# Attention and a routed feed-forward layer on one core: one-hots of token ranks in one f16 operation, other split and order of the products behind them

## The edit

Ranks are written as f16 (`rank16`), and one operation compares a constant with them for all eight groups at once (`own_hot`, group innermost). A rank of 128 and more has no one in `own_hot`, so `own_token` and `own` go. The late tiles get a one-hot of their own (`late_hot`) from the rank within its tile. ScalarE makes four of the eight float32 home products instead of six. Three dummies stand behind each home product but the last. GpSimd subtracts for the softmax (`zd`). Layer 1 of tile 1 runs ahead of layer 2 of tile 0, and both late products run together.

```diff
-        ACT_HOME, DVE_HOME, HOME_ORDER = (0, 1, 2, 3, 4, 5), (6, 7), (0, 1, 6, 2, 7, 3, 4, 5)
+        ACT_HOME, DVE_HOME, HOME_ORDER = (0, 1, 2, 3), (4, 5, 6, 7), (4, 0, 5, 1, 6, 2, 7, 3)
...
-        WARM_START, WARM_CTX, WARM_WQ, WARM_ROUTER, WARM_RANK, WARM_OWN, WARM_HOME = 28, 9, 5, 80, 28, 6, 8
+        WARM_START, WARM_CTX, WARM_WQ, WARM_ROUTER, WARM_RANK, WARM_OWN, WARM_HOT, WARM_HOME, WARM_TURN = 28, 9, 5, 80, 22, 2, 3, 10, 5
... GpSimd
+            pool.wait_ge(top_ready, T)
+            pool.tensor_tensor(zd[:, :, :], top[:, :, :], top[:, :, 0].unsqueeze(2).to_broadcast([P, T, 8]),
+                               ALU.subtract).then_inc(zd_ready, 1)
...
-            pool.wait_ge(lo_ready, 1)
-            for t in range(T - POOL_HOT, T):
-                ins = pool.tensor_scalar(lo_hot[:, t, :], lo_iota[:, :], lo[:, t:t + 1], None, ALU.is_equal)
-            ins.then_inc(pool_hot_ready, 1)
... ScalarE
             for t in ACT_HOME:
-                act.mul(home_hot[:, t, :], lo_hot[:, t, :], own[:, t, 0:1]).then_inc(act_home_ready, 1)
+                act.mul(home_hot[:, t, :], own_hot[:, :, t], chosen_first[:, t:t + 1]).then_inc(act_home_ready, 1)
             def step_and_next(j):
-                if j == 0:
-                    relu_half(0)
-                    copy_xsT(1)
-                elif j + 1 < T:
+                if j + 1 < T:
                     copy_xsT(j + 1)
                     relu_half(j)
... VectorE
-                rtok_at = step(dve.tensor_reduce(rtok[:, :], r3[:, :, :], AX_X, ALU.add))
-            settled(rtok_at)
-            dve.tensor_single_scalar(lo[:, :], rtok[:, :], P - 1, ALU.bitwise_and).then_inc(lo_ready, 1)
-            dve.wait_ge(chosen_token_ready, 1)
-            dve.scalar_tensor_tensor(out=own_token[:, :, :], in0=over_e(rtok[:, :], S), scalar=float(P), in1=chosen_token[:, :, :],
-                                     op0=ALU.is_lt, op1=ALU.mult).then_inc(own_token_ready, 1)
-            dve.wait_ge(lo_ready, 1)
-            for t in range(T - POOL_HOT):
-                ins = dve.tensor_scalar(lo_hot[:, t, :], lo_iota[:, :], lo[:, t:t + 1], None, ALU.is_equal)
-            ins.then_inc(dve_hot_ready, 1)
+                rank_at = step(dve.tensor_reduce(rank16[:, :], r3[:, :, :], AX_X, ALU.add))
+            settled(rank_at)
+            dve.tensor_tensor(own_hot[:, :, :], slot_iota[:, :, :], over_t(rank16[:, :], P), ALU.is_equal).then_inc(own_hot_ready, 1)
+            def home_products(part):
+                for t in part:
+                    dve.tensor_scalar(home_hot[:, t, :], own_hot[:, :, t], chosen_first[:, t:t + 1], None, ALU.mult).then_inc(
+                        dve_home_ready, 1)
+            home_products(DVE_HOME[:2])
             dve.wait_ge(own_ps, 1)
             dve.tensor_scalar(src_row[:, 0:S], own_slot, -1.0, 0.0, ALU.add, ALU.max).then_inc(src_ready, 1)
+            home_products(DVE_HOME[2:])
             dve.wait_ge(parts_ready, 1)
...
             def late_hits():
-                settled(moved_at)
-                tile_at = step(...)        
-                hit_at = step(...)
                 settled(hit_at)
                 dve.tensor_tensor(hit_token[:, :, :], ...).then_inc(hit_token_ready, 1)
+                dve.tensor_tensor(hit_scale[:, :, :, :], ...).then_inc(hit_scale_ready, 1)
...
                 if j == 0:
                     scale_rows(1)
                     relu_half(0)
-                    late_rows()
                 elif j == 1:
                     scale_rows(2)
+                    late_rows()
+                    relu_half(1)
                     late_goals()
+                    late_table()
                     dve.wait_ge(xsT_ps, 2)
                     scale_rows(3)
-                    relu_half(1)
-                    late_table()
...
             dve.wait_ge(b2_loaded, 16)
+            late_hot_rows()
             home_rows()
             add_b2(0)
             late_hits()
... TensorE
                     ins = pe.matmul(home_bank, home_hot[:, t, :], rows[:, t // I, t % I, 0:EXT + 1],
                                     start=t == HOME_ORDER[0], stop=t == HOME_ORDER[-1])
+                    if t != HOME_ORDER[-1]:
+                        keep_warm(WARM_HOT, bank[0])
...
                 if j == 0:
                     turn_x(0)
+                    keep_warm(WARM_TURN, bank[0])
                     layer1(0)
+                    turn_x(1)
+                elif j == 1:
+                    layer1(1)
                     late_slots()
+                    turn_x(2)
                     layer2(0)
-                    late_scales()
-                elif j == 1:
-                    turn_x(2)
-                    layer1(1)
```

More of the change, by code:

```diff
@@ L85, in xattn_moe_kernel @@
         half = sb("half", [P, I])
-        lo_iota = sb("lo_iota", [P, P], F16)
+        slot_iota = sb("slot_iota", [P, P, T], F16)
         e_iota = sb("e_iota", [P, E])
@@ L125, in xattn_moe_kernel @@
         moved = sb("moved", [P, T])
-        chosen_token, own_token = sb("chosen_token", [P, T, S], F16), sb("own_token", [P, T, S], F16)
-        own, own_scale = sb("own", [P, T, S]), sb("own_scale", [P, T, 3, S], BF16)
+        chosen_token, chosen_first = sb("chosen_token", [P, T, S], F16), sb("chosen_first", [P, T])
+        rank16, lo16 = sb("rank16", [P, T], F16), sb("lo16", [P, T], F16)
+        own_hot, late_hot = sb("own_hot", [P, P, T], F16), sb("late_hot", [P, P, T], F16)
+        own_scale = sb("own_scale", [P, T, 3, S], BF16)
         hit, hit_token = sb("hit", [P, T, T]), sb("hit_token", [P, T, T], F16)
@@ L131, in xattn_moe_kernel @@
         slot_scale = sb("slot_scale", [P, J])
-        lo_hot = sb("lo_hot", [P, T, P], F16)
         src_row, dst_row = sb("src_row", [P, J], U32), sb("dst_row", [P, J], U32)
@@ L167, in xattn_moe_kernel @@
         pick_ready, weight_ready, esum_ready = sem("pick_ready"), sem("weight_ready"), sem("esum_ready")
-        lo_ready, dve_hot_ready, pool_hot_ready = sem("lo_ready"), sem("dve_hot_ready"), sem("pool_hot_ready")
+        top_ready, own_hot_ready, chosen_first_ready = sem("top_ready"), sem("own_hot_ready"), sem("chosen_first_ready")
         chosen_ready, rank_ps, chosen_token_ready, scale_ready, parts_ready = (sem(n) for n in (
@@ L171, in xattn_moe_kernel @@
         rows_stored = sem("rows_stored")
[L172 to L175, removed]
+        own_ps, own_scale_ready, own_scale_ps = (sem(n) for n in ("own_ps", "own_scale_ready", "own_scale_ps"))
+        hit_token_ready, hit_scale_ready, late_ps = (sem(n) for n in ("hit_token_ready", "hit_scale_ready", "late_ps"))
         src_ready, dst_ready, table_ready = sem("src_ready"), sem("dst_ready"), sem("table_ready")
         late_src_ready = sem("late_src_ready")
-        own_ready, act_home_ready, dve_home_ready, home_ps = (sem(n) for n in (
-            "own_ready", "act_home_ready", "dve_home_ready", "home_ps"))
+        act_home_ready, dve_home_ready, home_ps = (sem(n) for n in ("act_home_ready", "dve_home_ready", "home_ps"))
         gathered = [sem(f"gathered{k}") for k in range(RING)]
@@ L228, in xattn_moe_kernel @@
         HALF = C // 2
-        POOL_HOT = 1
         def landed(j):
             return 16 * (j // RING + (1 if j % RING else 0))
-        ACT_HOME, DVE_HOME, HOME_ORDER = (0, 1, 2, 3, 4, 5), (6, 7), (0, 1, 6, 2, 7, 3, 4, 5)
+        ACT_HOME, DVE_HOME, HOME_ORDER = (0, 1, 2, 3), (4, 5, 6, 7), (4, 0, 5, 1, 6, 2, 7, 3)
         home_bank = bank[7][:, 0:EXT + 1]
@@ L328, in _ @@
             pool.memset(chosen[:, T, :], 0.0)
-            for tensor, pattern, base, step_p in ((lo_iota, [[1, P]], 0, 0), (e_iota, [[1, E]], 0, 0), (j_iota, [[1, T]], S, 0),
+            for tensor, pattern, base, step_p in ((slot_iota, [[1, P], [0, T]], 0, 0), (e_iota, [[1, E]], 0, 0), (j_iota, [[1, T]], S, 0),
                                                   (j_less_e, [[1, T], [-1, E]], S - 1, 0), (thr, [[P, T]], P, 0),
                                                   (token, [[SQ, B], [1, I]], 1, I)):
-                at = (tensor[:, :, :] if tensor is j_less_e else
+                at = (tensor[:, :, :] if tensor is j_less_e or tensor is slot_iota else
                       tensor[:, :].rearrange("p (b i) -> p b i", b=B) if tensor is token else tensor[:, :])
@@ L486, in relu_half @@
                                    bias=b1_of(j, e, c)).then_inc(act_h_ready, 1)
-            act.wait_ge(own_ready, 1)
-            act.wait_ge(dve_hot_ready, 1)
-            act.wait_ge(pool_hot_ready, 1)
+            act.wait_ge(chosen_first_ready, 1)
+            act.wait_ge(own_hot_ready, 1)
             for t in ACT_HOME:
-                act.mul(home_hot[:, t, :], lo_hot[:, t, :], own[:, t, 0:1]).then_inc(act_home_ready, 1)
+                act.mul(home_hot[:, t, :], own_hot[:, :, t], chosen_first[:, t:t + 1]).then_inc(act_home_ready, 1)
             def step_and_next(j):
-                if j == 0:
-                    relu_half(0)
-                    copy_xsT(1)
```

(91 more changed lines are left out.)

## What the kernel has to compute

```python
x = x + attention(layernorm(x), ctx)          # one head, width 128, softmax over 77 keys
f = layernorm(x)
scores = softmax(f @ gate_w + gate_b)         # 8 experts
topk_s, topk_i = top_k(scores, 2)
out = 0
for i in range(8):
    wi = weight of expert i for each token    # its score if chosen, else 0
    y = relu((f * wi) @ w1[i] + b1[i]) @ w2[i] + b2[i]
    out = where(wi > 0, y, out)
x = x + out
```

## The kernel as it stood

| | |
|---|---|
| time, median of three runs | 56.11 us (56.0 to 56.17) |
| time of the profiled execution | 56.02 us |
| its span in the profile | 54.3 us |
| TensorE busy | 45.9 us (85%) |
| VectorE busy | 33.9 us (62%) |
| ScalarE busy | 20.2 us (37%) |
| GpSimd busy | 28.0 us (52%) |
| granted TensorE clock, mean | 0.988 |

### One profiled run, no edit

How to read it: one execution, slowest core, us unless ns; L and a number is a source line. 1 busy time by engine, 2 the same in 40 slices (tenths; PEclk the granted TensorE clock), 3 DMA queues, 4 the chain that set the end, 5 groups by cost and what they waited for, 6 DMA issues and landing times.

```text
span 54.3 us, 1508 instructions
## 1 busy us (share of the span) xinstructions
PE 45.9 (85%) x477; PEld 43.4 (80%) x477; DVE 33.9 (62%) x184; ACT 20.2 (37%) x73; POOL 28.0 (52%) x55
## 2 busy tenths in 40 slices
PE   1999979999999997959978999999999999984000
PEld 1999768899999995949948999999999897973000
DVE  0009898446489699797973859996674576372000
ACT  4602446679366101009304363255145154500000
POOL 4700778000005901590966777477777775574720
PEclk9999999999999999999999999999999999999995
DMA  0399359999999969308522212237751221001110
GB/s 0 96 288 211 35 107 411 326 297 357 396 320 294 296 258 381 106 0 236 157 52 52 52 52 64 62 98 239 249 165 52 59 66 51 27 27 45 37 46 18
DMA packets 9290, 8.26 MB, mean 152 GB/s; under 512 B 1428, under 2 KB 7199, under 8 KB 9277
## 3 DMA queue, kind: packets, MB, share of 16 engines
q1 hardware_dynamic: 7784, 6.10, 37.5%
q0 software_dynamic: 608, 1.16, 8.3%
q10 hardware_dynamic: 885, 0.84, 4.5%
HBM read 6.22 MB, written 1.22 MB: 137 GB/s over the span
## 4 chain that ended last, share of the span: by engine, by line
PE 46%; DVE 16%; issue 10%; DVEq 7%; DMA 6%; POOL 4%; SPq 3%; ACT 2%; POOLq 0%; ACTq 0%
PE bank L1005 12%; PE bank L1039 9%; DMA bq_sb<-in_L_xattn_bq 6%; DVEq L210 5%; PE bank L890 4%; PE bank L979 4%; PE bank L931 4%; DVE lo_hot L695 2%; POOL out L370 2%; DVE top_at L646 2%; DVE hT L781 2%; POOL rstd L319 2%; PE bank L996 2%; PE bank L937 2%; PE bank L884 2%
## 5 line engine op out<-in xcount | busy, mean ns | idle before, releaser
L854 PE MATMUL bank<-ones_bf 128*128 128x128 bf16 x164 | 12.1, 239 | 1.2 <-POOL ones_bf L299 1.2
L854 PEld LDWEIGHTS bank<-ones_bf 128*128 128x128 bf16 x164 | 11.2, 109 | 1.2 <-POOL ones_bf L299 1.2
L370 POOL DMA_INDIRECT out<-y_sb,dst_row x10 | 9.9, 989 | 4.5 <-issue 2.4
L1039 PE MATMUL bank<-w_sb,hT 128*128 128x128 f32 (+1 forms) x80 | 10.9, 278 | 0.3
L365 POOL DMA_INDIRECT gat<-token_rows,src_row x9 | 8.9, 988 | 4.2 <-issue 2.1
L1039 PEld LDWEIGHTS bank<-w_sb,hT 128*128 128x128 f32 x80 | 9.8, 191 | 0.7 <-issue 0.7
L319 POOL TENSOR_TENSOR rstd<-varp,half 128x4 f32<-128x4 f32 x4 | 4.1, 1032 | 11.2 <-DVE varp L612 7.6
L781 DVE TENSOR_SCALAR hT<-bank,b1T 128x128 f32<-128x128 f32 x20 | 6.1, 344 | 3.8 <-PE bank L1005 3.1
L1005 PE MATMUL bank<-xsT,w_sb 128*128 128x128 f32 x56 | 7.3, 277 | 0.4 <-ACT xsT L479 0.4
L1005 PEld LDWEIGHTS bank<-xsT,w_sb 128*128 128x128 f32 x56 | 6.8, 192 | 0.5 <-ACT xsT L479 0.5
L485 ACT ACTIVATE hT<-bank,b1T 128x128 f32<-128x128 f32 x20 | 6.3, 367 | 2.4 <-PE bank L1005 1.5
(11 more groups left out here) (154 smaller groups left out, 71.8 us busy)
## 6 DMA issues: line engine op xcount, KB each, us to landing
w_sb<-in_L_ffn_w SPq DMA_DIRECT2D x9, 256.0 KB, 7.4
w_sb<-in_L_ffn_w SPq DMA_DIRECT2D x1, 1024.0 KB, 8.5
w_sb<-in_L_ffn_w SPq DMA_DIRECT2D x1, 768.0 KB, 5.0
w_more<-w_sb SPq DMA_DIRECT2D x3, 256.0 KB, 2.7
token_rows<-rows ACTq DMA_DIRECT2D x2, 276.0 KB, 5.0
x_sb<-in_x SPq DMA_DIRECT2D x2, 256.0 KB, 3.7
b_wide<-in_L_ffn_b SPq DMA_DIRECT2D x1, 512.0 KB, 8.1
out<-y_sb,dst_row POOLq DMA_INDIRECT x10, 2.5
```

The costliest lines, as they stand in the source:

```text
L370: pool.indirect_dma_start(out_dram, bass.IndirectOffsetOnAxis(dst_row[:, j:j + 1], 0), y_sb[:, j, :], None, bounds_check=N - 1, oob_is_err ...
L854: pe.matmul(to[:, 0:P], ones_bf[:, :], ones_bf[:, :], start=True, stop=True)
L1039: ins = pe.matmul(y_bank[j % 2][:, 0:D], hT[:, j % 2, c], w2_of(j, e, c), start=c == 0, stop=c == C - 1)
```

## On the chip

Slower: a run takes 4.4% more time than it did.

The changed kernel takes 58.62 us (median of six runs, 58.41 to 58.72) against 56.12 us before: ratio 1.0443, 95% interval 1.0421 to 1.0465, so 2.5 us slower. The profiled execution took 58.65 us, its span is 56.9 us against 54.3. TensorE's granted clock reads 1.00 of full speed from 22.9 to 36 us in both, and 90% or more in every fortieth of the span but the last.

What follows compares the result with a forecast made beforehand. A serial VectorE, TensorE and ScalarE chain from router to first expert tile bounds the kernel; TensorE is full from the third tile. Later xs +0.2, order +0.15, fourth xs 0.1: sum given as +0.4, so 56.5 us, range 55.9 to 57.2.

Steps and rivals of the forecast that it cites:

- VectorE's one-hots would be ready almost 1 us earlier: VectorE before the first expert tile: one f16 operation of 0.75 us replaces seven one-hots, which come near 23.3 us.
- f32 price of 1.25 us: VectorE's one-hot operation: 1024 elements at 1.07 ns each, from measured f32 operations; f16 was estimated quicker, at 0.75 us.
- the home products would end at 27.4 us: TensorE before the first xs: scale product, six home products and 15 dummies (0.9 us more) end near 27.4, as before.
- a scale product from 25.0: TensorE ahead of the home products: the scale product waits for four VectorE products and can start near 25.0.
- VectorE would come free with its second one-hot 0.2 us later than before: VectorE ahead of xs: starts 0.9 us earlier, adds tile_of, hit and a 0.75 us one-hot, free near 27.7; +0.2 us.
- the new order of the tiles costs 0.15 us net plus 0.1 for the fourth `xs`: TensorE after xs: a second copy wait shows, about +0.15 us net; the fourth xs behind VectorE's late table may add 0.1.
- the wait for an uncovered copy: TensorE at layer 1 of tile 1: a 0.36 us copy wait seen a second time, formerly hidden under layer 2.

## Afterwards

### Why the prediction had the side right and the size wrong

The forecast was 56.5 us, 0.4 slower, in a range of 55.9 to 57.2. The kernel took 58.62 us against 56.12, slower by 2.5 us. The main cause is what the change puts around its one-hot operation: a new order of the first tiles (0.71 us), dummies between the home products (0.69) and a larger constant (0.49). Undone together (the constant written after the first layer norm, no dummies between home products, the old order of the first tiles) they took 1.77 us off the time, to 56.85 us. With the second one-hot also put behind the first `xs` the kernel took 56.39 us, which can't be told from before in time.

**That VectorE's one-hots would be ready almost 1 us earlier: right, counted from the ranks.** The operation was sized at 0.75 us and took 0.69; from the start of the rank's sum (22.45 us before, 22.93 after) to the last one-hot it takes 0.95 us where before it took 1.81. The forecast's f32 price of 1.25 us for 1024 elements was about what f16 also costs once the rank operand is read with step 0 in its innermost dimension: 1.23 us with the one-hots laid out by group. The Trainium skill, "VectorE: DVE Perf Modes", section "What auto-detection actually checks", asks for every tensor to be 16-bit with step 1 or -1 for the double rate of an operation on two tensors; 0.69 against 1.23 us agrees, with the step counted in the innermost dimension, as the quick form too has a step of 0 further out.

**That the home products would end at 27.4 us: wrong, this step failed.** Counted from the ranks, as the times before are, they ended at 28.37 (28.85 us, less 0.48 by which the ranks came late). The step was too short by its own terms already: a scale product from 25.0, 0.20 us of it ahead of the home products as before, 1.65 us for the six products and 0.9 for 15 dummies make 27.75.

```profile
25.50 0.35 PE L986 MATMUL bank<-own_scale,lo_hot 128*128 128x21 bf16 x8
```

The line is from the timeline before. In the changed kernel the scale product took 0.67 us and stood 0.52 us ahead of the home products, 0.32 more, and the dummies cost 1.1 us (the six products and the dummies took from 26.09 to 28.85 us, and 1.65 us without the dummies). So TensorE, not VectorE, released `xs`, at 28.90.

**That VectorE would come free with its second one-hot 0.2 us later than before: right in kind, and its size by luck.** `moved`, the short operation ahead of that stretch, ended only 0.43 us earlier counted from the ranks and not 0.9, with four home products of VectorE ahead of it (0.59 + 0.57 us) instead of two (0.48). But the terms named, 0.9 us earlier and 1.14 for the three added operations, give 27.4 and not the 27.7 that was written, and this slip of 0.3 us made up for most of the 0.47: it was 27.81. This limit stood in the shadow of the home products: without the dummies the stretch from the ranks to `xs` was 5.28 us, against 5.97 with them and 5.00 before, and then the second one-hot ended last.

**That the new order of the tiles costs 0.15 us net plus 0.1 for the fourth `xs`: right in kind, too small by far.** With the old order alone put back, the stretch from the first `xs` to layer 1 of the fourth tile fell from 7.76 to 7.05 us. The forecast took the wait for an uncovered copy as 0.36 us, which is the idle time of the matmuls; the weight loads ahead of them waited 0.55 us in the same place before:

```profile
28.67 0.97 PEld L1005 LDWEIGHTS bank<-xsT,w_sb 128*128 128x128 f32 x8 [0.55 <-ACT xsT L479]
```

For the second such copy after the change it is 0.59 us, and ahead of the transposition that reads the fourth `xs` another 0.13, near the 0.1 named. The two make 0.72 us, the 0.71 that the old order gave back: no part of the wait was hidden elsewhere, and the net of 0.15 was mis-sized.

**What the forecast didn't see: a larger constant, and reads with a step.** GpSimd's iota grew to 1024 elements and 1.63 us and fell on the first layer norm, where one VectorE operation took 1675 ns instead of 340. From the start of that layer norm's scaling to the ranks the change took 16.05 us; with the constant written after it 15.55, as before (15.56): 0.49 us. The Trainium skill, "SBUF — State Buffer", section "Who interferes with whom", says that VectorE in one of its 2-port modes, which a `tensor_scalar` can enter, contends with GpSimd for a shared pair of ports, and that the first to issue holds the pair for its whole instruction while the other stands still. The trace agrees in order and length: the iota began at 8.32 us, the long normalisation at 8.36, and they took 1.63 us and 1675 ns. That the normalisation ran in such a mode is not shown.

The layout with the group innermost, which makes the one-hot operation quick, has every reader take each eighth f16 element. A weight load of the first one-hot then took 168 ns in the median instead of 96, one of the second 157 to 160 instead of 96, ScalarE's product 508 instead of 384, VectorE's 334 instead of 280. In the late products alone this was 0.46 us on the path: with the three parts undone, laying the one-hots out by group took the stretch from the first `xs` to layer 1 of the fourth tile from 7.03 to 6.57 us, to what it was before (6.59). The Trainium skill, "Advanced Engine Details and Errata", section "SBUF Cachelines", speaks of 16-byte lines and of a penalty when every access goes to another line; eight f16 elements are 16 bytes, and the slower reads agree.

So the sum is: 0.49 us for the constant, 0.69 for the dummies, 0.71 for the order, 0.46 for the stepped late loads, about 0.37 for the second one-hot in front of `xs`, less 0.09 us that remain of the quicker one-hots: 2.63 us of span, against 2.6 measured. These terms are steps from one kernel to the next, so that they meet the total is no check of its own; the time with three of them undone is one, 1.77 us less where their stages give 1.89.

### What to carry to other kernels

An operation that gets quicker by its output's layout is paid for by all who read that layout: cost the readers too, four sets of weight loads here, and the products of ScalarE and VectorE. Look at where a new constant is written and who works beside it, even far ahead of the change. And count what stands between the gain and the next shared wait: 0.86 us of earlier one-hots were worth 0.09 us at the first `xs` even with the dummies gone and the second one-hot behind it. In that kernel the scale product still started 0.40 us earlier than before, counted from the ranks, but its stepped weight loads took most of this again: the home products followed 0.52 us behind its start, where before it was 0.20.

### What the runs showed of the hardware that I had not expected

- A VectorE normalisation on SBUF stood for the whole length of a GpSimd iota (1675 ns beside 1.63 us), and in the other direction GpSimd's operation on 8 elements took 0.70 us beside the 0.69 us one-hot, where 0.20 was usual before.
- The iota of 1024 elements took 1.62 us with eight equal values in a row and 1.03 us as eight runs of 0 to 127.
- A stepped read of f16 cost every reader that was tried: a weight load 168 against 96 ns, a ScalarE product of 128 elements 508 against 384, a VectorE product 334 against 280.
